# Placing block-diagonal queries by eight on-chip transfers per step, and loading images as contiguous rows

**Trace summary.** One profiled execution on the slowest core, in us unless ns is written; L12 is line 12 of the kernel. 1 busy time (PEld: TensorE's weight loads), 2 busy tenths in 40 slices (PEclk: granted clock), 3 DMA queues, 4 the chain that ended last, 5 costly groups with the idle time before them and its releaser, 6 DMA issues.

```text
span 760.5 us, 30045 instructions
## 1 busy us (share of the span) xinstructions
PE 582.8 (77%) x10894; PEld 438.2 (58%) x10894; DVE 698.6 (92%) x1925; ACT 554.2 (73%) x1228; POOL 559.7 (74%) x768
## 2 busy tenths in 40 slices
PE   2566666666666556764599999999999999999995
PEld 1355555555555555663366666666666666666664
DVE  4799999999999989996499999999999999999994
ACT  3788888888888754541278887888788878887884
POOL 5766666666666426665178888888888888888887
PEclk9966766656666565555599999999999999999999
DMA  8945009000001300000000000000000000000000
GB/s 118 106 46 46 2 0 84 0 0 0 0 0 44 84 2 1 0 1 0 1 3 16 11 7 11 10 7 7 14 7 7 7 14 7 7 7 14 8 10 12
DMA packets 72008, 13.69 MB, mean 18 GB/s; under 512 B 71129, under 2 KB 71130, under 8 KB 71770
## 3 DMA queue, kind: packets, MB, share of 16 engines
q1 hardware_dynamic: 71962, 13.05, 12.4%
HBM read 9.84 MB, written 3.21 MB: 17 GB/s over the span
## 4 chain that ended last, share of the span: by engine, by line
DVE 35%; POOL 24%; issue 21%; PE 9%; ACT 6%; SPq 2%; POOLq 1%; DVEq 1%; DMA 0%; ACTq 0%
POOL yc L481 11%; POOL acc L487 9%; DVE xrep L655 5%; DVE px L708 4%; DVE ln_n L304 4%; DVE spread_buf L685 3%; DVE o_l L698 2%; DVE hl L857 2%; SPq L205 2%; DVE spread_buf L661 2%; DVE smax L280 2%; POOL xt L314 2%; DVE ssum L666 2%; PE ps L901 2%; ACT hh L604 2%
## 5 line engine op out<-in xcount | busy, mean ns | idle before, releaser
L857 DVE SCALAR_TENSOR_TENSOR hl<-ps,hh 128x512 f16<-128x512 f32 (+1 forms) x400 | 259.3, 668 | 6.0 <-ACT hh L604 2.7
L604 ACT ACTIVATE hh<-ps 128x512 f16<-128x512 f32 (+1 forms) x400 | 232.8, 587 | 37.8 <-PE ps L1042 37.4
L1057 PE MATMUL ps<-f_h,hh 128*128 128x64 f16 x1600 | 181.9, 193 | 18.4 <-DVE hl L857 18.3
L1057 PEld LDWEIGHTS ps<-f_h,hh 128*128 128x128 f16 x1600 | 147.4, 98 | 76.5 <-DVE hl L857 39.1
L1059 PE MATMUL ps<-f_h,hl 128*128 128x64 f16 x1600 | 182.0, 193 | 0.0
L1058 PE MATMUL ps<-f_l,hh 128*128 128x64 f16 x1600 | 181.9, 193 | 0.0
L1058 PEld LDWEIGHTS ps<-f_l,hh 128*128 128x128 f16 x1600 | 143.9, 98 | 19.7
L481 POOL TENSOR_TENSOR yc<-ye,comb 128x256 f32<-128x256 f32 (+1 forms) x200 | 130.3, 652 | 29.0 <-ACT ye L612 11.1
L1041 PE MATMUL ps<-xa,w_h 128*128 128x512 f16 (+1 forms) x400 | 151.0, 377 | 0.0
L1042 PE MATMUL ps<-xb,w_l 128*128 128x512 f16 (+1 forms) x400 | 150.4, 376 | 0.0
L1059 PEld LDWEIGHTS ps<-f_h,hl 128*128 128x128 f16 x1600 | 144.2, 98 | 0.0
(11 more groups left out here) (147 smaller groups left out, 1616.4 us busy)
## 6 DMA issues: line engine op xcount, KB each, us to landing
img<-in_x SPq DMA_DIRECT2D x6, 729.0 KB, 7.6
out_dram<-acc SPq DMA_DIRECT2D x24, 128.0 KB, 1.9
img<-in_x SPq DMA_DIRECT2D x2, 513.0 KB, 7.0
img<-in_f SPq DMA_DIRECT2D x1, 1024.0 KB, 4.9
img<-in_f SPq DMA_DIRECT2D x1, 512.0 KB, 6.8
img<-in_fb SPq DMA_DIRECT2D x1, 512.0 KB, 8.5
img<-in_x SPq DMA_DIRECT2D x2, 216.0 KB, 4.2
img<-in_x SPq DMA_DIRECT2D x14, 27.0 KB, 6.3
```

The costliest lines, as they stand in the source:

```text
L604: nc.scalar.activation(hh[e % 2][:, m, 0:n], z_src(e, m, n), ACT.Relu).then_inc(S["h_hi"], 1)
L857: nc.vector.scalar_tensor_tensor(hl[e % 2][:, m, 0:n], z_src(e, m, n), 0.0, hh[e % 2][:, m, 0:n], ALU.max, ALU.subtract).then_inc(S["h_lo" ...
L1057: nc.tensor.matmul(dst, hi, f2_h[:, f * NM + m, :], start=False, stop=False, skip_group_check=True)
```

**Timings so far.**

| | us |
|---|---|
| three timed runs | 762.32, 763.28, 761.82; median 762.32 |
| span of the profiled execution (its only recorded time) | 760.5 |
| busy over the span: PE / DVE / ACT / POOL | 582.8 / 698.6 / 554.2 / 559.7 |
| stretch 133 to 190 us (57 us, inside attention): PE / DVE / ACT / POOL busy | 37.05 / 55.95 / 47.36 / 38.52 |
| granted TensorE clock in that stretch, share of full speed | 0.65 |
| DMA queue q1 | 71,962 packets, 13.05 MB |
| out_dram stores, median from issue to landing | 1.9 |

**Computes.**

```python
# x: (4, 64, 56, 56); windows of 4x4 tokens, 8 heads of 8 channels, shifted by 2 in both directions
qkv = (x as tokens) @ w1.T + b1
qkv = jnp.roll(qkv, (-2, -2), axis=(1, 2))
# split into windows: Q, K, V of shape (b, 8 heads, 14, 14, 16 tokens, 8 channels)
wei = jnp.einsum('bhijpe,bhijqe->bhijpq', Q, K) / scale + pos_emb[...]   # masks in last row / column of windows
attn = softmax(wei)
out = jnp.einsum('bhijpq,bhijqe->bhijpe', attn, V) ... @ w2.T + b2
# then: class token added, layer norm + linear attention with residual,
# layer norm + mixture of 8 experts (top 2) with residual
```

**Change tried.** Weights and biases of the queries and keys are reordered so that each head has 16 neighbouring partitions: 8 with the rounded values, 8 with the remainders. ScalarE writes `q_m`, which is the rounded query in the remainder rows and zero in the others; the VectorE then makes `q_s` for all 128 partitions, transposed to (query in window, window). Eight transfers on the sync queue copy each head's 16 rows into that head's block of `qx`, whose other blocks were set to zero once. A window's weights are then read from `qx` with a distance of 28 elements between columns. Images are loaded unshifted as contiguous rows, two extra rows behind them, and GpSimd moves the two wrapped columns once per image. GpSimd's steps are unrolled, and the order of stages on ScalarE and the VectorE is changed.

```diff
+        def place_queries(eng, g):
+            eng.wait_ge(S["q_lo"], g + 1)
+            if g >= 2:
+                eng.wait_ge(S["s_done"], g - 1)
+            ...
+            for h in range(NH):
+                rows = slice(h * QROWS, (h + 1) * QROWS)
+                eng.dma_start(qx[g % 2][rows, h * WIN:(h + 1) * WIN, :].rearrange("p j w -> p (j w)"),
+                              q_s[rows, :, :].rearrange("p j w -> p (j w)")).then_inc(S["qx_placed"], 16)
         # image rows
-                    for (dx, sx, nx) in ((0, s, WD - s), (WD - s, 0, s)):
-                        eng.dma_start(d[:, dy:dy + ny, dx:dx + nx],
-                                      x[b, :, sy:sy + ny, sx:sx + nx]).then_inc(S[name], 16)
+                eng.dma_start(img[C * half:C * half + C, slot, at * WD:(at + hi - lo) * WD],
+                              x[b, :, lo:hi, :].rearrange("c y x -> c (y x)")).then_inc(S[name], 16)
         # sync queue
-            load_image(sp, 1)
-            for b in range(2, B):
-                sp.wait_ge(S["xs_lo"], 2 * ABB * (b - 1))
-                load_image(sp, b)
+            for g in range(AB):
+                place_queries(sp, g)
+                if g == 0:
+                    sp.wait_ge(S["xs_lo"], 2 * 2)
+                    load_image(sp, 1)
+                if g % ABB == ABB - 1 and 2 <= g // ABB + 2 < B:
+                    sp.wait_ge(S["xs_lo"], 2 * (g + 1))
+                    load_image(sp, g // ABB + 2)
         # GpSimd, once per image (and once for the first rows)
+            def wrap_columns(n, slot, last):
+                ...
+                nc.gpsimd.tensor_copy(strip[:, 0:ny, :], body[:, WS // 2:last, 0:2]).then_inc(S["strip"], 1)
+                nc.gpsimd.tensor_copy(after[:, WS // 2:last, 0:2], strip[:, 0:ny, :]).then_inc(S["strip"], 1)
-            attn_steps([(low_part, 5), (normalise, 4), (shift, 3), (k_low, 2), (take_tokens, 0)], pool.Fori)
+            attn_steps([(low_part, 5), (normalise, 4), (shift, 3), (k_low, 2), (take_tokens, 0)], None)
         # ScalarE
-                nc.scalar.activation(q_s[:, :], ps_q, ACT.Identity, bias=bias_q[:, :]).then_inc(S["q_hi"], 1)
+                nc.scalar.activation(q_m[:, :], ps_q, ACT.Identity, bias=bias_q_low[:, :],
+                                     scale=low_rows[:, :]).then_inc(S["q_hi"], 1)
-                for h in range(ACT_HEADS):
-                    ins = nc.scalar.activation(qx[u % 2][:, :, h, :], q3, ACT.Copy, scale=head_m[:, h:h + 1])
-            attn_steps([(p_high, 5), (q_high, 2), (k_high, 2), (v_high, 5), (spread, 2), (o_high, 6), (exp, 3)], act.Fori)
+            attn_steps([(q_high, 2), (k_high, 2), (p_high, 5), (v_high, 5), (o_high, 6), (exp, 3)], act.Fori)
         # VectorE
-            for u in range(2):
-                nc.vector.memset(vx[u][:, :, :, :], 0.0).then_inc(S["vx_zero"], 1)
+            for i in range(4):
+                nc.vector.memset(spread_buf[:, i, :], 0.0).then_inc(S["zeroed"], 1)
-                nc.vector.scalar_tensor_tensor(q_s[C:P, :], ps_q[C:P], bias_q[C:P, :], q_s[C:P, :], ALU.add,
+                if past(g, 1):
+                    dve.wait_ge(S["qx_placed"], g * (NH * 16))
+                nc.vector.scalar_tensor_tensor(q_s[:, :, :].rearrange("p j w -> p w j"), ps_q.rearrange("p (w j) -> p w j", j=WIN),
+                                               bias_q[:, :], q_m[:, :].rearrange("p (w j) -> p w j", j=WIN), ALU.add,
                                                 ALU.subtract).then_inc(S["q_lo"], 1)
-                for h in range(ACT_HEADS, NH):
-                    ins = nc.vector.tensor_scalar(qx[u % 2][:, :, h, :], q3, head_m[:, h:h + 1], None, ALU.mult)
-            attn_steps([(sums, 4), (scores, 3), (reciprocals, 4), (q_low, 2), (maxima, 3), (pairs, 5),
-                        (replicate, 4), (spread, 2), (turn, 4), (v_low, 5), (o_low, 6)], dve.Fori)
+            attn_steps([(q_low, 2), (sums, 4), (reciprocals, 4), (replicate, 4), (scores, 3), (maxima, 3), (pairs, 5),
+                        (turn, 4), (v_low, 5), (o_low, 6)], dve.Fori)
         # TensorE, scores of a window
-                    q = qx[u % 2][:, w, :, :].rearrange("p h q -> p (h q)")
+                    q = qx[u % 2][:, :, w]
```

More of the change, by code:

```diff
@@ L38 @@
 MASKED = -1e30
+IMG_SLOT = (HT + 3) * WD
 TINY = float(np.finfo(np.float32).tiny)
@@ L57, in swin_linattn_moe @@
         wst = sb("first_consts", [P, first.shape[1]])
-        _, _, _, w2_f, _, bias_q, bias_k, head_m, pair_m, bias_v, b2_bc = \
-            places(wst, [P, P, C, C, E, 1, 1, NH, 2, P, C])
+        _, _, _, w2_f, _, bias_q, bias_k, low_rows, bias_q_low, pair_m, bias_v, b2_bc = \
+            places(wst, [P, P, C, C, E, 1, 1, 1, 1, 2, P, C])
         wpk_h = sb("weights_h", [P, 3 * P + E], F16)
@@ L78, in swin_linattn_moe @@
         one_rows = sb("one_rows", [P, P], F16)
-        img = sb("img", [P, 2 * HT, WD])
+        img = sb("img", [P, 2, IMG_SLOT])
+        strip = sb("strip", [P, HT, 2])
         xs = [sb(f"xs{i}", [P, AT], F16) for i in range(4)]
@@ L83, in swin_linattn_moe @@
         k_h, k_l = sb("k_h", [P, AT], F16), sb("k_l", [P, AT], F16)
-        q_s = sb("q_s", [P, AT], F16)
+        q_s, q_m = sb("q_s", [P, WIN, NW], F16), sb("q_m", [P, AT], F16)
         spread_buf = sb("spread_buf", [P, 4, NW * P], F16)
-        qx = [spread_buf[:, i, :].rearrange("p (w h q) -> p w h q", h=NH, q=WIN) for i in range(2)]
+        qx = [spread_buf[:, i, :].rearrange("p (j w) -> p j w", w=NW) for i in range(2)]
         sc = [sb(f"sc{i}", [P, AT]) for i in range(2)]
@@ L133, in swin_linattn_moe @@
         flat = img[:, :, :].rearrange("p a b -> p (a b)")
+        FB1 = HT * WD
         w1_f = flat[:, 0:E * HID]
         f2_f = flat[:, E * HID:E * HID + E * NM * C]
-        fb1_f = flat[C:P, HT * WD:HT * WD + E * HID]
-        fb2_f = flat[:, HT * WD + E * HID:HT * WD + E * HID + E * C]
+        fb1_f = flat[C:P, FB1:FB1 + E * HID]
+        fb2_f = flat[:, FB1 + E * HID:FB1 + E * HID + E * C]
         ps = ctx.enter_context(nc.psum_tensor("ps", [P, 8 * 512], F32))
@@ L153, in swin_linattn_moe @@
         ps_y, ps_gate = bank(7)[:, 0:NT * C], bank(6)[:, NT * C:NT * C + NT * E]
-        ACT_HEADS = 5
         def ps_t1(u):
@@ L180, in o_dst @@
             return buf[:, bass.ds(g * AT + ip * AT // 2, AT // 2)].rearrange("p (a j b) -> p j a b", a=WS, b=WS)
-        names = ("consts tables late vx_zero img_top img w_hi split xs_ready xs_lo xrep_ready k_hi k_lo q_hi q_lo qx_dve qx_act "
+        names = ("consts tables late zeroed img_top img0 img1 strip w_hi split xs_ready xs_lo xrep_ready k_hi k_lo q_hi q_lo qx_placed "
                  "qk_done v_done s_done o_done v_hi v_lo sc_ready max_ready shift_ready exp_ready sum_ready rec_ready "
@@ L193, in swin_linattn_moe, with load_rows @@
         block = ctx.enter_context(nc.Block())
-        TOP = 4 * WS
-        def load_rows(eng, b, name, pieces):
-            s = WS // 2
+        TOP = 4 * WS + WS // 2
+        QROWS = P // NH
+        def load_rows(eng, b, slot, name, lo, hi, at):
             for half in range(2):
-                d = img[C * half:C * half + C, HT * (b % 2):HT * (b % 2) + HT, :]
-                for dy, sy, ny in pieces:
-                    for (dx, sx, nx) in ((0, s, WD - s), (WD - s, 0, s)):
-                        eng.dma_start(d[:, dy:dy + ny, dx:dx + nx],
-                                      x[b, :, sy:sy + ny, sx:sx + nx]).then_inc(S[name], 16)
-        def load_image(eng, b):
[L209 to L215, removed]
+                eng.dma_start(img[C * half:C * half + C, slot, at * WD:(at + hi - lo) * WD],
+                              x[b, :, lo:hi, :].rearrange("c y x -> c (y x)")).then_inc(S[name], 16)
+        def load_image(eng, b):
+            load_rows(eng, b, b % 2, f"img{b % 2}", 0, HT, 0)
+            load_rows(eng, b, b % 2, f"img{b % 2}", 0, WS // 2, HT)
+        IMG = 4 * 16
+        def place_queries(eng, g):
+            eng.wait_ge(S["q_lo"], g + 1)
+            if g >= 2:
+                eng.wait_ge(S["s_done"], g - 1)
+            else:
+                eng.wait_ge(S["zeroed"], 2)
+            for h in range(NH):
+                rows = slice(h * QROWS, (h + 1) * QROWS)
+                eng.dma_start(qx[g % 2][rows, h * WIN:(h + 1) * WIN, :].rearrange("p j w -> p (j w)"),
+                              q_s[rows, :, :].rearrange("p j w -> p (j w)")).then_inc(S["qx_placed"], 16)
         def attn_steps(stages, loop):
@@ L225, in step @@
                         fn(s - lag, (u - lag) % 4)
+            if loop is None:
+                for s in range(AB + depth):
+                    step(s, s % 4, True)
+                return
             for s in range(lead):
@@ L241, in _ @@
         def _(sp):
-            load_rows(sp, 0, "img_top", ((0, WS // 2, TOP),))
+            load_rows(sp, 0, 1, "img_top", 0, TOP, 0)
             sp.dma_start(wst[:, :], first).then_inc(S["consts"], 16)
@@ L395, in _ @@
```

(52 more changed lines are left out.)

**Effect.** The kernel now needs 5.5% more time.

The changed kernel took 804.62 us (median of 4 runs, 803.47 to 805.36) against 762.07 us before: a ratio of 1.0552, 95% interval 1.0539 to 1.0565. It is slower by 42.6 us, where about 740 us and a range of 727 to 778 had been given.

A forecast was written before the change was run, and what follows sets the result against it. The prediction took the VectorE to bound the attention loop. About 25 steps losing 0.93 us each give 23 us: 762.3 - 23 + 1 is about 740 us, range 727 to 778, with a 0.68 chance of faster.

The forecast's parts named there:

- The VectorE sets the pace: Attention loop: VectorE busy 55.95 of 57 us; dropping three masked copies takes 0.93 us off a 9.19 us step, about 8.26.
- q_low, the subtraction that writes the queries, stays at 691 ns: VectorE in the attention loop: 691 ns, measured for 64 partitions, was kept for 128 partitions with a strided write.
- The transfers lie beside this path: Sync queue: eight issues of 0.34 us cost about 2.7 us, landing 2 us; queries placed 5 us after q_low, off the path.
- 0 to 3 us won at the start: Kernel start: contiguous rows end GpSimd's 4.57 us wait for the first image, but filling the pipeline passes through the transfers.
- 1 or 2 us lost where image loads share the queue: Query transfers on the queue shared with image loads: a loss of 1 or 2 us.
- Strongest way to the other side: TensorE score matmuls: weights 28 elements apart take four times as long, 10.4 us a step, ending near 793 us; slower 0.27.

**Why the prediction was wrong.**

The main cause of the 42.6 us is the layout that the transfers brought with them: queries stored with 28 elements (56 bytes) between a window's neighbouring columns. TensorE reads its weights over this distance, and the 56 score matmuls of a step start over 3.5 us in place of 1.5 us. The kernel before with only its weights read this way took 787.1 us, 25.5 us more; the changed kernel with only its weights read from neighbouring elements took 777.8 us, 26.8 us less. The same distance in the VectorE's write accounts for the rest: with both the write and the weight read over neighbouring elements the changed kernel took 756.8 us, 5 to 6 us under the kernel before.

The step that failed is the one that put this layout into the sum at nothing: the VectorE's instruction that writes the queries was kept at its old time, the score matmuls too, and the VectorE's saved work was counted as saved time. Point by point:

- "The VectorE sets the pace, 9.19 us a step, and without its three masked copies (0.93 us) a step falls to 8.26 us": the first half was right for the kernel before, though in some of its steps the chain of waits already passed over the score matmuls. The copies did go, but the VectorE won nothing: its busy time is 9.0 us a step before and 9.1 us after, and it waits besides.
- "q_low, the subtraction that writes the queries, stays at 691 ns for 128 partitions with a strided write": this is the term of the sum that failed first. It took 2324 ns, 1.6 us a step more, over half as much again as the masked copies gave back. Written over neighbouring elements, the same 128 partitions took 675 ns, so it was the distance and not the partitions.
- "The transfers lie beside this path, eight issues cost about 2.7 us": the 0.34 us for an issue was the shortest one in view, a transfer of 1 KB. Here an issue took 0.59 us and came every 0.63 us, so eight cost 5.0 us, and the landing 1.76 us. By the chain of waits of the changed kernel they lie on a path, from q_low to the scores. With one transfer of the same bytes in place of eight the kernel took 791.9 us, 12.7 us less: 5.4 us of that while the pipeline fills and 3.5 us in three steps behind image loads, but a steady step stayed at 10.0 to 10.2 us.
- "0 to 3 us won at the start": the wait for the image went, as forecast (the third block's tokens were taken at 17.62 us in place of 21.16), but the first xrep copy (tokens repeated for the value matmuls) came 7.6 us later, since each of the first steps passes through q_low and the transfers one after the other.
- "1 or 2 us lost where image loads share the queue": the three steps behind such loads took 11.0 to 11.6 us in place of some 10.15, about 3 us together.
- "Strongest way to the other side: the weights read 28 elements apart take four times as long, TensorE needs 10.4 us a step, about 793 us", with a chance of 0.27 for slower: this named the right cause and missed how it is paid. The distance costs a factor of 2.4 (3.51 against 1.49 us), and TensorE is not full: 44.65 of 57 us, or 8.0 us a step, so it is luck that 10.4 us lies near the 10.2 us measured for a step. A step is set by rings of waits that hold the scores. Keys may be written only when the last scores are done, and from there ScalarE and GpSimd pass through six instructions to the keys' remainders, which the next scores need. One such round took 10.2 us in the kernel with one transfer, 3.5 us of it scores. I had priced each engine's work by itself, and not the way round.

The parts do not add up, and that fits rings. With q_low over neighbouring elements alone the kernel took 796.7 us, 7.9 us less; the weights alone gave 26.8; both gave 47.9. While the scores were slow, a shorter q_low left the steady step as it was and let the VectorE wait longer for the value matmuls (38.2 us in 180, in place of 18.9). ScalarE's copy of the attention weights had stood ahead of the keys before the change and behind them after it. Putting it back ahead, with q_low over neighbouring elements, gave another 10 to 11 us (785.6 us): the new order of stages had closed part of the ring.

The Trainium skill's page "SBUF — State Buffer", section "Door 1: The DMA port swizzle", says that SBUF has lines of 16 bytes and that an access that goes to a new line each time pays a penalty. The traces agree: at 56 bytes every element is in another line, and the weight reading takes 2.4 times and the VectorE's write 3.4 times as long; that lines are the reason, no run here shows.

What stays open: the 756.8 us were measured with queries in the wrong places, so a layout that keeps both accesses over neighbouring elements and still puts the queries right has not been timed. How much of the remaining gain of 5 to 6 us is owed to the images and how much to the masked copies was not taken apart, and neither the image loads nor the new order of stages was timed by itself.

**What to carry to other kernels.**

When a transfer replaces a copy, price the layout that it forces on the instruction that writes its source and on the one that reads its target: here these two cost more than the copies removed. Before an engine's saved work is counted as saved time, follow the ring from a slowed instruction through every engine's order back to itself; with several rings of nearly one length, mending one alone gives little.

**What the runs showed of the hardware.**

- A weight read of 128 fp16 columns, 56 bytes apart, lets a 16-column matmul start every 64 ns, against 27 ns for neighbouring columns, at granted clocks of 0.56 and 0.65. The spacing was 64 ns at 0.67 too, in the kernel before with only its weights read this way.
- A VectorE write of 448 fp16 elements per partition, 56 bytes apart, takes 2324 ns against 675 ns for neighbouring elements.
- The xrep copy, the same instruction in both kernels, took 628 ns after the change and 1450 ns before. In the kernel before it took 0.62 us once, when no GpSimd instruction was running as it started, and 1.45 us from the next step on, with k_low running. Its timeline, VectorE and then GpSimd:

```profile
29.26 0.62 DVE L655 COPY xrep<-xs 128x1792 f16<-128x1792 f16 x1
...
37.53 1.45 DVE L655 COPY xrep<-xs 128x1792 f16<-128x1792 f16 x1
```

```profile
29.43 1.26 POOL L423 TENSOR_TENSOR sc<-sc,smax 128x448 f32<-128x448 f32 x1 [0.36 <-DVE smax L648]
...
37.32 1.18 POOL L436 TENSOR_TENSOR k_l<-hh,k_h 128x448 f16<-128x448 f32 x1
```

The one that starts second is the longer one: the GpSimd subtraction that began 0.17 us into the copy took 1.26 us, against 1.09 us in later steps. The Trainium skill's page "SBUF — State Buffer", section "Who interferes with whom", says that VectorE and GpSimd share one pair of ports as an exclusive lock; these rows agree. So moving an instruction in the order gave the VectorE 0.8 us a step here, though the copy itself was not changed. The two px copies went the other way by 0.5 us together (792 to 1041 ns each).
